# Two graph layers in one kernel: the split of the layer-2 edge features at a later place, the second pass with a standing record, and setup transfers on two queues

### What is the reference?

```python
h = maximum(layernorm(x), 0)
x = x + L0(h, edge_attr_4, edge_attr_8)      # L0 ends with gates and h + feats
h = maximum(layernorm(x), 0)
x = x + L1(h, node_vec1, edge_attr_4, edge_attr_10)

# in each layer, for an edge e = (src, dst), with s = 64 scalars and v = 32 vectors
w   = act(edge_features @ fc1) @ fc2         # layer 1: 8 features, layer 2: 10
msg = products of w, the linear maps of h[src], and edge_attr_4
agg = segment_sum(msg, dst)
out = agg @ W2 + linear maps of h            # layer 1: silu gates
```

### What does the change do?

The split of the layer-2 features runs in the turns 30, 33, 36 and so on, and the nine stores of a piece go out in three turns, three in each. The list of the second pass begins with a standing record of one chunk (its rows are written where no node lies), its length is one more than what is left over, and the last lane is no longer taken to have less done. In the setup nine of ScalarE's eighteen small transfers are issued by SyncE.

```diff
+SECOND_AT, SECOND_EVERY = 30, 3
-    long_base = nc.dram_tensor("long_base", [GRIDS, P, 2 * D], F32, kind="Internal").ap()
+    long_base = nc.dram_tensor("long_base", [GRIDS + 1, P, 2 * D], F32, kind="Internal").ap()
...
             lanes.store(sp, 0)
+            sp.wait_ge(s_wparts, 1)
+            for g in range(PARTS):
+                at = PARTS * PARTS * nf + g
+                sp.dma_start(fc1_parts[at:at + 1, :], w_parts[nf:nf + 1, g, :]).then_inc(s_stack, 16)
+                for j in range(PAIR):
+                    sp.dma_start(b2_parts[j * HALF + g:j * HALF + g + 1, :], b_parts[:, g, :]).then_inc(s_stack, 16)
             lanes.spread(sp, 0)
...
                     act.dma_start(fc1_parts[at:at + (nf - 1) * PARTS + 1:PARTS, :], w_parts[0:nf, g, :]).then_inc(s_stack, 16)
-                at = PARTS * PARTS * nf + g
-                act.dma_start(fc1_parts[at:at + 1, :], w_parts[nf:nf + 1, g, :]).then_inc(s_stack, 16)
-                for j in range(PAIR):
-                    act.dma_start(b2_parts[j * HALF + g:j * HALF + g + 1, :], b_parts[:, g, :]).then_inc(s_stack, 16)
...
-            pool.memset(dflt[:, :, 0:2], 0)
+            pool.memset(dflt[:, :, 0:1], ROWS - P)
+            pool.memset(dflt[:, :, 1:2], 0)
             pool.memset(dflt[:, :, 2:3], 1)
...
+    def turn(self, n):
+        return divmod(n - SECOND_AT, SECOND_EVERY)
...
-    def sync(self, sp, step):
-        if 0 <= step < self.n:
+    def sync(self, sp, n):
+        step, g = self.turn(n)
+        if 0 <= step < self.n and g == 0:
...
             sp.wait_ge(self.s_cast, self.casts(c, PARTS - 1))
-            sp.wait_ge(self.s_parts, self.parts0 + 16 * PARTS * PARTS * c)
-            for g in range(PARTS):
-                for i in range(PARTS):
-                    at = (i * PARTS + g) * self.nf + c * FEATS
-                    to = self.parts_out[at:at + FEATS, :].rearrange("f (p r) -> p f r", p=P)
-                    sp.dma_start(to, self.part[:, c % STAGES, g, :, :]).then_inc(self.s_parts, 16)
+            if g == 0:
+                sp.wait_ge(self.s_parts, self.parts0 + 16 * PARTS * PARTS * c)
+            for i in range(PARTS):
+                at = (i * PARTS + g) * self.nf + c * FEATS
+                to = self.parts_out[at:at + FEATS, :].rearrange("f (p r) -> p f r", p=P)
+                sp.dma_start(to, self.part[:, c % STAGES, g, :, :]).then_inc(self.s_parts, 16)
...
-    def scalar(self, act, step):
+    def scalar(self, act, n):
+        step, sub = self.turn(n)
+        if sub:
+            return
...
-        dve.tensor_scalar(self.cap[:, :], self.lane_f[:, :], LANES - 1.5, -1.0, ALU.is_gt, ALU.mult)
...
-        self.link(dve, dve.scalar_tensor_tensor(out=done[:, :], in0=done[:, :], scalar=self.ok[:, 0:1], in1=self.cap[:, :], op0=ALU.mult, op1=ALU.min))
+        self.link(dve, dve.tensor_scalar(done[:, :], done[:, :], self.ok[:, 0:1], float(PER_LANE), ALU.mult, ALU.min))
...
-        dve.tensor_copy(self.tot_i[:, :], left[:, LANES - 1:LANES])
+        dve.tensor_scalar(self.tot_i[:, :], left[:, LANES - 1:LANES], 1.0, None, ALU.add)
...
-        self.link(dve, dve.tensor_scalar(pos[:, :], pos[:, :], -2.0 * LISTED, None, ALU.add))
+        self.link(dve, dve.tensor_scalar(pos[:, :], pos[:, :], 1.0 - 2.0 * LISTED, None, ALU.add))
```

More of the change, by code:

```diff
@@ L506, in sync @@
             sp.wait_ge(self.s_cast, self.casts(c, PARTS - 1))
-            sp.wait_ge(self.s_parts, self.parts0 + 16 * PARTS * PARTS * c)
-            for g in range(PARTS):
-                for i in range(PARTS):
-                    at = (i * PARTS + g) * self.nf + c * FEATS
-                    to = self.parts_out[at:at + FEATS, :].rearrange("f (p r) -> p f r", p=P)
-                    sp.dma_start(to, self.part[:, c % STAGES, g, :, :]).then_inc(self.s_parts, 16)
+            if g == 0:
[4 more added lines that the diff above has]
+                sp.dma_start(to, self.part[:, c % STAGES, g, :, :]).then_inc(self.s_parts, 16)
         if step == STAGES + self.n:
             sp.wait_ge(self.s_wparts, 2)
[L515 to L518, removed]
-    def scalar(self, act, step):
+            for i in range(PARTS):
+                at = (g * PARTS + i) * self.nf
+                sp.dma_start(self.fc1[at:at + self.nf, :], self.w_parts[:, g, :]).then_inc(self.s_parts, 16)
+    def scalar(self, act, n):
+        step, sub = self.turn(n)
+        if sub:
+            return
         for g in range(PARTS):
@@ L531, in scalar, with vector @@
                 act.copy(self.part[:, c % STAGES, g, :, :], self.e[:, c % STAGES, :, :]).then_inc(self.s_cast, 1)
-    def vector(self, dve, step):
+    def vector(self, dve, n):
+        step, sub = self.turn(n)
+        if sub:
+            return
         for g in range(PARTS - 1):
@@ L640, in __init__ @@
         self.start = sb("lane_start", [P, LANES])
-        self.cap = sb("lane_cap", [P, LANES])
         self.done = sb("lane_done", [P, LANES])
@@ L678, in begin @@
         self.link(dve, dve.tensor_scalar(self.lane_of[:, :], self.tile_i[:, :], 1.0 / PER_LANE, 0.5 / PER_LANE - 0.5, ALU.mult, ALU.add))
-        self.link(dve, dve.tensor_scalar(self.cap[:, :], self.cap[:, :], float(PER_LANE), None, ALU.add))
         self.link(dve, dve.tensor_scalar(self.lane_of[:, :], self.lane_of[:, :], ROUND, -ROUND, ALU.add, ALU.add))
@@ L741, in tables @@
         eng.wait_ge(self.s_table, 32)
-        return eng.value_load(self.table[:, 4 * LISTED:4 * LISTED + 1], min_val=1, max_val=GRIDS)
+        return eng.value_load(self.table[:, 4 * LISTED:4 * LISTED + 1], min_val=1, max_val=GRIDS + 1)
     def field(self, eng, f, k, low, high):
@@ L891, in second_pass @@
             with eng.Fori(0, n_chunks) as j:
-                before = eng.snap(q, min_val=0, max_val=GRIDS * CHUNKS)
+                before = eng.snap(q, min_val=0, max_val=(GRIDS + 1) * CHUNKS)
                 chunk(Turn(before + NB, f + NB, before, RING, 0, 1, True), record, j)
                 eng.reg_add(q, q, 1)
-            done = eng.snap(q, min_val=1, max_val=GRIDS * CHUNKS)
+            done = eng.snap(q, min_val=1, max_val=(GRIDS + 1) * CHUNKS)
             finish(Turn(done + (NB - 1), f + NB, done - 1, RING, 0, 1, True), record, f)
```

### Where does the old version spend its time?

How to read it: one execution, slowest core, us unless ns; L and a number is a source line. 1 busy time by engine, 2 the same in 40 slices (tenths; PEclk the granted TensorE clock), 3 DMA queues, 4 the chain that set the end, 5 groups by cost and what they waited for, 6 DMA issues and landing times. The chain is left out here.

```text
span 2485.2 us, 79413 instructions
## 1 busy us (share of the span) xinstructions
PE 2207.7 (89%) x22034; PEld 2071.0 (83%) x22035; DVE 1918.2 (77%) x8668; ACT 1933.1 (78%) x5178; POOL 1529.9 (62%) x1928
## 2 busy tenths in 40 slices
PE   0679999999999999999999999449999999999996
PEld 0578888898888898889999999339989998998995
DVE  5758788888888888888889898217777777777774
ACT  1658788788887887788899898218888887888884
POOL 4647677787787887777777776134554554554540
PEclk9979999999999999999999999559999999999997
DMA  5644444444444444444444443126776776776771
GB/s 156 175 129 120 114 124 120 116 127 121 124 124 120 124 127 121 115 123 132 128 132 135 130 130 105 61 65 185 191 190 175 192 193 169 190 191 175 192 193 50
DMA packets 498576, 346.78 MB, mean 140 GB/s; under 512 B 188441, under 2 KB 484523, under 8 KB 498139
## 3 DMA queue, kind: packets, MB, share of 16 engines
q1 hardware_dynamic: 400380, 204.91, 31.7%
q0 software_dynamic: 41568, 69.58, 11.6%
q10 hardware_dynamic: 56192, 67.22, 7.7%
HBM read 194.48 MB, written 146.95 MB: 137 GB/s over the span
## 5 line engine op out<-in xcount | busy, mean ns | idle before, releaser
L1035 POOL DMA_INDIRECT xg<-table,from_row x412 | 398.0, 966 | 438.0 <-DVE msg L1208 218.0
L1597 PE MATMUL out_ps<-w_out,aggT 128*128 128x128 f32 (+1 forms) x4932 | 609.9, 274 | 34.2 <-issue 26.8
L1597 PEld LDWEIGHTS out_ps<-w_out,aggT 128*128 128x128 f32 x4932 | 596.1, 195 | 39.7 <-issue 33.2
L1035 POOL DMA_INDIRECT xg<-in_x,win x412 | 468.6, 1137 | 166.0 <-issue 117.6
L1582 PE MATMUL agg_ps<-sel,msg 128*128 128x128 f32 x3720 | 530.0, 284 | 34.9 <-issue 20.1
L1582 PEld LDWEIGHTS agg_ps<-sel,msg 128*128 128x128 f32 x3720 | 467.3, 196 | 45.1 <-issue 29.1
L1413 ACT ACTIVATE msg<-pw,win 128x64 f32<-128x64 f32 x1236 | 342.2, 352 | 8.0 <-DVE pw L1189 5.3
L1424 ACT COPY aggT<-agg_ps 128x768 f32<-128x768 f32 (+1 forms) x310 | 247.0, 797 | 112.7 <-PE agg_ps L1582 73.2
L1458 ACT ACTIVATE kept<-out_ps,a_sb 128x320 f32<-128x320 f32 x410 | 193.2, 522 | 69.6 <-PE out_ps L1626 55.6
L1048 POOL TENSOR_TENSOR rs<-ve,neghalf 128x4 f32<-128x4 f32 x207 | 227.0, 1097 | 17.2
L1057 POOL TENSOR_SCALAR ve<-mv 128x2 f32<-128x2 f32 x206 | 72.8, 353 | 266.6 <-DVE mv L1249 240.8
(11 more groups left out here) (195 smaller groups left out, 5082.4 us busy)
## 6 DMA issues: line engine op xcount, KB each, us to landing
base_tab<-kept ACTq DMA_DIRECT2D x205, 320.0 KB
kept<-base_tab SPq DMA_DIRECT2D x205, 320.0 KB
xn<-in_x SPq DMA_DIRECT2D x412, 80.5 KB, 1.8
table<-kept SPq DMA_DIRECT2D x410, 80.0 KB
out<-kept SPq DMA_DIRECT2D x410, 80.0 KB
ee_sb<-ee_parts SPq DMA_DIRECT2D x412, 22.5 KB, 1.6
ee_parts<-part SPq DMA_DIRECT2D x45, 196.0 KB
ee_sb<-ee_parts SPq DMA_DIRECT2D x412, 18.0 KB
```

Of the source, the lines that this page charges most:

```text
L1035: pool.indirect_dma_start(out=xg[:, t.slot, j, 0:D], out_offset=None, in_=edge_rows, in_offset=bass.IndirectOffsetOnAxis(ap=at, axis=0)).t ...
L1597: ins = pe.matmul(rows[0:NT, j, c0:c1], aggT[:, t.half, j, k, :], w[f"out{k}_"][:, :], start=fresh, stop=True, skip_group_check=not fresh)
```

### How fast was the old version?

| | |
|---|---|
| time, median of 3 runs | 2480.81 us (2477.05 to 2482.4) |
| the profiled execution | 2486.95 us, span 2485.2 us |
| TensorE, VectorE, ScalarE, GpSimd busy | 89%, 77%, 78%, 62% |
| three casts of the split in one turn (L531, ScalarE) | 2.34 us |
| two subtractions of the split in one turn (L540, VectorE) | 1.88 us |
| issue of the nine stores of one turn (L512, SyncE) | 5.55 us |

### Faster or slower?

The edit saved 1.7% of the run time.

| | before | after |
|---|---|---|
| time, median of 8 runs | 2480.83 us (2472.91 to 2486.19) | 2439.22 us (2427.77 to 2449.36) |
| the profiled execution, span | 2485.2 us | 2425.7 us |

The kernel became 1.7% faster: the ratio is 0.9832, with a 95% interval of 0.9804 to 0.9861, which is 41.6 us by the medians. 2427 us had been forecast, so the gain fell 12 us short of the sum.

What follows compares the result with a forecast made beforehand. Layer 1 was taken as bound by TensorE when undisturbed. Gains of 20 us (split), 5 (setup) and 28.9 (second passes) summed to 53.9 us, so 2427 us, between 2411 and 2447.

Steps and rivals of the forecast that it cites:

- the sum: Whole kernel: 20 us from the split, 5 from the setup and 28.9 from the second passes, 53.9 us in all.
- the second pass: End of each layer: a standing record saves one of two serial chunks, 18.4 us in layer 1, 10.5 in layer 2.
- The risk that the tile had been a real remainder: Last lane: second passes grow by about 52 us instead of shrinking by 29, near 2508 us; slower given 0.03.
- the price of the moved split: Layer 1 from turn 30: 15 casts enter turns where ScalarE is already 87% busy, charged 8 us.
- the stall: Layer 1's first turns: TensorE almost stands still during 45 feature stores; 28 us, of which 20 stay as gain.
- the setup: Before layer 1: ScalarE's issue of small weight copies holds layer 1 back; half moved to SyncE saves 5 us.

### Why was the prediction right in its direction and 12 us too low?

**What was right.** A gain was forecast, 2427 us in a range of 2411 to 2447, and 2439.2 us came. The larger part of it is the second pass. Before, each layer ended with one tile of two chunks in series; the standing record leaves one chunk. With the list put back as it was and all else kept as changed, the ratio rose from 0.9832 to 0.993: the record is worth 24 us (about 12 either way) of the 41.6. The traces put 21.4 us on layer 1's chunk and 10.4 us on layer 2's, where 18.4 and 10.5 had been read from the distance of two sums. The risk that the tile had been a real remainder didn't come true: after the change there is one sum of a chunk in each layer.

**What was wrong: the price of the moved split.** The prediction charged 8 us for it, by ScalarE's load alone and without a working. It costs 29 us by the traces before and after (the turns 33 to 60 took 227.4 us and not 198.4), and 33.5 us against the changed kernel with the split back in the first turns (193.9 us). ScalarE's load is not what costs: with the same stores put off, one in a turn, six of the casts ran in the turns 33 to 60, and these took 192.7 us. What the prediction left out is SyncE's time to issue the stores. The other side was too small as well: the start and the first 33 turns became 44.4 us shorter, where 28 for the stall and 5 for the setup had been put. The two errors partly cancel, and that is luck: 15 us by turn 60 in place of 25. By the ratios of whole runs, 0.9883 with the split in the first turns and 0.9832 as changed, the move is worth 13 us, and its interval reaches zero. A stall was mostly taken to another place.

**Why it costs that: SyncE has hardly any time left in a turn of layer 1.** The loss comes with the stores. In the timeline of SyncE's issues in some of those turns (start us, us) transfer follows transfer; the two longest breaks, of 0.62 and 0.75 us, hold instructions of SyncE that this view leaves out:

```profile
436.83 1.97 SPq L958 DMA_DIRECT2D table<-kept  x2
438.85 1.54 SPq L521 DMA_DIRECT2D ee_parts<-part  x3
440.43 0.49 SPq L591 DMA_DIRECT2D plan_all<-plan  x1
441.54 0.01 SPq L923 DMA_DIRECT2D win<-in_edge_rec  x1
442.30 0.28 SPq L928 DMA_DIRECT2D ee_sb<-ee_parts  x1
442.81 0.35 SPq L923 DMA_DIRECT2D win<-in_edge_rec  x1
443.35 0.82 SPq L928 DMA_DIRECT2D ee_sb<-ee_parts  x1
444.38 0.87 SPq L981 DMA_DIRECT2D xn<-in_x  x2
445.51 0.93 SPq L958 DMA_DIRECT2D table<-kept  x2
446.49 1.48 SPq L521 DMA_DIRECT2D ee_parts<-part  x3
```

Counted over the turns 42 to 60, gaps of more than 0.6 us between SyncE's recorded instructions add up to 0.07 us of a turn of 8.86 us; in the turns 60 to 120 of the same execution it is 0.67 us of 7.15 us. Three stores take 1.5 us to issue, so they don't fit, and the store of the new rows (`table<-kept`), which stands in the same order, goes out late: up to 10.2 us after ScalarE had written the rows, where it was up to 7.9 us with the split in the first turns. From issue to landing it took 1.6 us and 1.4 us (medians), so it is the issue that came late. The code lets VectorE write a row buffer again only when that store has landed. VectorE's waits after the change from 361 to 521 us (total, times, longest):

```profile
DVE kept L1134 <- DMA table<-kept: 18.0, 7, 3.9
```

In the turns 42 to 60 with the split in the first turns the same wait adds up to 3.9 us, and 4.0 us more before the same line end at nothing that the profile names. TensorE then has to wait, and its clock falls. TensorE and VectorE in the timeline, after the change:

```profile
439.81 0.39 PE L1593 MATMUL agg_ps<-sel,msg 128*128 128x128 f32 x2
440.99 0.56 DVE L1134 TENSOR_TENSOR kept<-xn,hn 128x384 f32<-128x384 f32 x1 [3.00 <-DMA table<-kept]
441.46 0.48 DVE L1237 TENSOR_TENSOR kept<-kept,fe 128x320 f32<-128x320 f32 x1
442.05 1.86 PE L1608 MATMUL out_ps<-w_out,aggT 128*128 128x128 f32 x12 [1.85 <-ACT aggT L1435]
443.84 1.49 PE L1615 MATMUL out_ps<-w_sc,hT 64*128 64x96 f32 x12
...
1530.41 0.86 PE L1615 MATMUL out_ps<-w_sc,hT 64*128 64x96 f32 x12
```

By the code L1608 waits for VectorE's L1237, which comes right behind the delayed L1134. In the turns 42 to 60 it waited five times for more than 1.8 us, 10.9 us together (3.0 us with the split in the first turns), and each time it began 0.1 us after L1237 had ended; the releaser that the view names, here ScalarE's `aggT`, had been done 0.4 us before L1608 began. Behind each of the five waits, and nowhere else in these turns, the granted clock fell, to 0.50 in the 9 us from 372, 423, 444, 485 and 512 us.

The twelve matmuls of L1615 take 0.86 us where nothing disturbs them (the last line) and 1.49 us here, behind a gap of 1.85 us: the lower of the clock's two levels, 1.2 and 2.4 GHz. Over the turns 42 to 60 the clock was 0.84, and TensorE was busy for 144.22 us with what takes 121.88 us at 1.00. A gap is so paid twice, and the second time is the larger: 22.3 us of the 29.4.

**What tells this from its rivals.** With an eighth of the data in each store, and as many issues, the turns 42 to 60 still took 154.4 us in place of 159.5, though the DMA engines were at 0.44: the data isn't the main cause. With one wide store for three, the same data in a third of the issues, they took 149.2 us, though the time of the whole kernel showed no gain. The rest of the loss there stands in large part in the turns 55 to 60, which took 47.4 us with the wide store and as changed, and 35.2 us with the split in the first turns: SyncE issues nine copies of weights in them, 2 KB and 0.75 us each, and the wide store left these as they were. With one store in a turn, in three times as many turns, 20 of 27 us of the cost stayed: it isn't that three are too many at once. And three transfers of 512 bytes in each of 18 turns without any split made those turns 15.5 us longer, 0.86 us a turn, at a clock of 0.91, and the kernel 0.85% slower: issues alone do it.

What stays open is the rest of the loss in the turns 41 to 55, 7.3 us with the wide store. The five pieces share four buffers, so ScalarE once waited 5.0 us for the stores; a fifth buffer wasn't tried. Nor is it known why the kernels with an eighth of the data and with one store in a turn had lower medians than their turns explain; their intervals allow scatter.

The Trainium skill, "DMA: Bandwidth & Descriptors", section "Rules for kernel authors", says that spreading transfers over the queues of SP, ACT and GpSimd gains no bandwidth and only saves issue time. No run here moved the stores to another queue. The Trainium skill, "Perfetto Trace Analysis", section "What 'DMA-bound' means", names an issuing engine whose track is solid with transfers as a limit of its own. The trace agrees in the main: with its moves between registers counted in, SyncE's track has gaps of 0.07 us a turn.

**The setup.** SyncE's first load of layer 1 was issued at 38.62 us in place of 41.50: 2.9 us, where 5 had been put. With the setup as changed and only the split put back, turn 0 came at 66.0 us, 3.5 us earlier than before. ScalarE's share ends 6 us earlier, but SyncE's own nine copies end at 34.02 us, and the copy of the plan that goes out behind them is issued at 34.06 us, 1.2 us later than before.

### What carries over to other kernels?

Before work is moved into a busy stretch, count the issues of the engine that starts its transfers as well as the busy time of the compute engines: SyncE isn't counted as busy on the profile's page, and here it had 0.67 us to spare in a turn of 7.15 us. Count issues and not bytes: the turns with nine copies of 2 KB grew by some 12 us. Fewer, wider transfers were worth more than smaller ones: a third of the issues took back 10.3 us of those turns, an eighth of the data 5.1 us. Where TensorE is the limit, read the clock of the stretch before pricing a wait: 29.4 us lost were 7.1 us of gaps and 22.3 us of matmuls at a lower clock.

### What was not expected of the hardware?

What a transfer takes to issue doesn't follow its bytes. The stores of the split took 425 ns for 588 KB, 469 ns for 196 KB and 423 ns for 24.5 KB (medians), and a single row of 512 bytes 281 ns; but a copy of 2 KB of weights took 750 ns, and a load of 18 KB of edge features 834 ns:

```profile
L928 SPq DMA_DIRECT2D ee_sb<-ee_parts x38: 255/834/1441, 361.3 to 518.0; - x38
```

Why these two take longer wasn't tested. The granted clock fell behind single waits of 1.9 to 2.8 us in a kernel whose TensorE was otherwise busy for 90% of the time.
